# Row copies across a layer seam on two issuers, and an unfold ahead of a reciprocal

**Profiler page.** How to read it: one execution, slowest core, us unless ns; L and a number is a source line. 1 busy time by engine, 2 the same in 40 slices (tenths; PEclk the granted TensorE clock), 3 DMA queues, 4 the chain that set the end, 5 groups by cost and what they waited for, 6 DMA issues and landing times. The chain is left out here.

```text
span 977.0 us, 11874 instructions; the slowest of 8 cores (966.2 to 977.0 us)
## 1 busy us (share of the span) xinstructions
PE 809.5 (83%) x4236; PEld 630.2 (65%) x4236; DVE 680.1 (70%) x965; ACT 351.5 (36%) x519; POOL 313.1 (32%) x197
## 2 busy tenths in 40 slices
PE   0467799899968499999999999959599997899670
PEld 0355599899964388788778878848434442697460
DVE  3789997959634747887999875431369996267855
ACT  3468866939306714321222111112121111363330
POOL 0000000000000000277777777030068885033447
PEclk9989999899987599999999999979969999898875
DMA  9000000000035200000000000122054593201015
GB/s 191 0 1 1 1 2 1 1 1 1 1 82 123 46 1 1 0 1 1 1 1 0 1 1 22 45 70 85 1 135 87 147 112 48 96 1 36 1 35 137
DMA packets 32906, 37.05 MB, mean 38 GB/s; under 512 B 10737, under 2 KB 28497, under 8 KB 31218
## 3 DMA queue, kind: packets, MB, share of 16 engines
q1 hardware_dynamic: 30930, 35.82, 16.2%
q10 hardware_dynamic: 1920, 0.48, 0.3%
HBM read 25.91 MB, written 4.19 MB: 31 GB/s over the span
## 5 line engine op out<-in xcount | busy, mean ns | idle before, releaser
L1060 POOL TENSOR_TENSOR lines<-lines,PRE 128x1024 f32<-128x1024 f32 x64 | 157.3, 2458 | 122.8 <-DVE PRE L1161 116.4
L221 DVE TENSOR_TENSOR a_D<-a_iota,a_COORD 128x1024 f32<-128x1024 f32 x96 | 116.6, 1216 | 20.6 <-PE a_P L389 20.6
L314 ACT ACTIVATE a_D<-a_D 128x1024 f32<-128x1024 f32 x96 | 105.3, 1097 | 52.4 <-DVE a_D L221 52.2
L389 PE MATMUL a_P<-a_D 128*128 128x128 f32 x768 | 100.1, 283 | 25.1 <-DVE a_D L539 22.3
L389 PEld LDWEIGHTS a_P<-a_D 128*128 128x128 f32 x768 | 92.7, 194 | 39.7 <-DVE a_D L539 33.5
L1054 POOL MEMSET lines<- 128x1152 f32 x2 | 2.1, 1058 | 324.0 <-POOLq L58 324.0
L1161 DVE SCALAR_TENSOR_TENSOR PRE<-b_P,b_b3m,b_Y 128x1024 f32<-128x1024 f32 x64 | 81.8, 1281 | 29.2 <-PE b_P L1038 29.1
L944 PE MATMUL b_P<-b_G,b_W0P 128*128 128x512 f32 x288 | 92.8, 410 | 6.3 <-ACT b_W0P L849 6.3
L1740 DVE TENSOR_TENSOR WP<-d_P,g_G 128x512 f32<-128x512 f32 x144 | 90.7, 683 | 4.8 <-PE d_P L1678 3.6
L406 PE MATMUL a_P<-lines,a_XT 128*128 128x128 f32 x768 | 89.2, 280 | 4.5 <-ACT lines L320 3.1
L406 PEld LDWEIGHTS a_P<-lines,a_XT 128*128 128x128 f32 x768 | 88.7, 197 | 5.6 <-issue 5.6
(11 more groups left out here) (304 smaller groups left out, 1269.5 us busy)
## 6 DMA issues: line engine op xcount, KB each, us to landing
WP<-in_w_pairs_dram SPq DMA_DIRECT2D x4, 2080.0 KB, 11.2
a_D<-in_x_dram SPq DMA_DIRECT2D x8, 512.0 KB, 12.6
lines<-in_x_dram SPq DMA_DIRECT2D x8, 512.0 KB, 14.5
lines<-lines SPq DMA_DIRECT2D x128, 32.0 KB, 4.9
out_dram<-lines SPq DMA_DIRECT2D x8, 512.0 KB, 3.6
WP<-in_pairs_dram SPq DMA_DIRECT2D x8, 384.0 KB, 9.0
g_WT<-WP SPq DMA_DIRECT2D x24, 72.0 KB, 4.2
PRE<-in_pairs_dram SPq DMA_DIRECT2D x4, 384.0 KB, 5.6
```

The lines of the kernel that those rows point to most:

```text
L221: return nc.vector.tensor_tensor(D[:, g % UN], bc(iota[:, :].unsqueeze(1).unsqueeze(1), [128, 2, GR, 128]), bc(COORD[:, :, at:at + GR].uns ...
L314: nc.scalar.activation(flat(g), flat(g), ACT.Abs).then_inc(abs_ready, 1)
L389: mm = nc.tensor.matmul(P[:, ROWS[g % 4], 128 * r:128 * r + 128], D[:, g % UN, 0, r, :], D[:, g % UN, 1, r, :], start=True, stop=True)
L1060: nc.gpsimd.tensor_tensor(pair(T, p), pair(T, p), PROD[:, (p * ADDS + t - 1) % NS], ALU.add).then_inc(added, 1)
```

**Starting point.**

| | us |
|---|---|
| median of the timed runs (980.86 to 982.33) | 981.6 |
| profiled execution's own time | 978.78 |
| its span, slowest core (core 4) | 977.0 |
| spans of the 8 cores | 966.2 to 977.0 |
| TensorE busy, of the span | 809.5 (83%) |
| VectorE busy | 680.1 (70%) |
| ScalarE busy | 351.5 (36%) |
| GpSimd busy | 313.1 (32%) |
| one reciprocal of VectorE (16 of them) | 3.348 |
| TensorE busy between 850 and 915 us | 64.54 of 65 |
| TensorE busy between 824 and 835 us | 0.01 of 11 |

**Computes.**

```python
def dht2(x):                                   # 128 x 128 images
    y = jnp.einsum('bimn,gn->bimg', x, cas_col)
    return jnp.einsum('mf,bimn->bifn', cas_row, y)
...
def _L3_conv_ref(x, weights1, weights2):
    cos_part = dht2(x)
    sin_part = dht2(jnp.flip(x, axis=(-2, -1)))
    phase = jnp.arctan2(sin_part, cos_part)
    out_dht = jnp.zeros((b, cout, s1, s2), dtype=x.dtype)
    out_dht = out_dht.at[:, :, :m1, :m2].set(compl_mul2d(cos_part[:, :, :m1, :m2], weights1))
    out_dht = out_dht.at[:, :, -m1:, :m2].set(compl_mul2d(cos_part[:, :, -m1:, :m2], weights2))
    y = idht2(out_dht)
    return y * jnp.cos(phase)
...
x = x + _L2_conv_ref(_gn(x), ...)   # layer 2: filters per pixel, 9 taps
x = x + _L3_conv_ref(_gn(x), ...)   # layer 3: Hartley transform, 64 channels, 16 x 16 modes mixed
```

**Modification.** Layer 2's copies of the last two tiles (14 and 15) are split: SyncE issues those of image half 0, ScalarE those of half 1, ahead of its square of that tile. These 16 copies count on a semaphore of their own, `last_rows`, that outlives the phase; SyncE waits only for the copies of tiles 0 to 13 at the phase's end, and TensorE waits for the others in layer 3, ahead of its first matmul. In layer 3 VectorE's `unfold` in slot 11 stands ahead of the reciprocal of that slot, `inverse1` moves from slot 11 to slot 12, three rounds of `inverse2` and `finish` stand in slots 13 to 15, and the fourth follows the loop.

```diff
+        def rows_out(issuer, n, h):
+            issuer.wait_ge(acc_ev, n + 1)
+            for r in range(TR * n, TR * n + TR):
+                issuer.dma_start(XY[HR * h + r:HR * h + r + 1, :, :], T[64 * h:64 * h + 64, r, :]
+                                 ).then_inc(rows_loaded if n < NT - 2 else last_rows, 16)
...
-                sp.wait_ge(acc_ev, n + 1)
-                for r in range(TR * n, TR * n + TR):
-                    for h in range(2):
-                        sp.dma_start(XY[HR * h + r:HR * h + r + 1, :, :], T[64 * h:64 * h + 64, r, :]).then_inc(rows_loaded, 16)
-            sp.wait_ge(rows_loaded, 16 * W)
+                for h in range(1 if n >= NT - 2 else 2):
+                    rows_out(sp, n, h)
+            sp.wait_ge(rows_loaded, 16 * 2 * TR * (NT - 2))
...
             for n in range(NT):
+                if n >= NT - 2:
+                    rows_out(act, n, 1)
                 square(n)
...
-    ROUNDS = (12, 13, 14, 15)
+    ROUNDS = (13, 14, 15)
...
+            pe.wait_ge(last_rows, 16 * 4 * TR)
             firsts = 0
...
-                if i == MIXES + 6:
+                if i == MIXES + 7:
                     inverse1()
                 if i in ROUNDS:
                     inverse2(ROUNDS.index(i))
+            inverse2(3)
...
-                if 1 <= i < NG - 1:
-                    invert(i - 1)
                 if i == MIXES + 6:
                     unfold()
-                if i in ROUNDS and i < NG - 1:
+                if i >= 1:
+                    invert(i - 1)
+                if i in ROUNDS:
                     for j in range(4 * ROUNDS.index(i), 4 * ROUNDS.index(i) + 4):
                         finish(j)
-            invert(NG - 2)
-            finish(NG - 4)
             invert(NG - 1)
-            for j in range(NG - 3, NG):
+            for j in range(NG - 4, NG):
                 finish(j)
```

More of the change, by code:

```diff
@@ L1507, in _, with layer2_apply @@
                                        ).then_inc(edges_ready, 1)
-def layer2_apply(nc, R, WP, image, ahead, totals):
+def layer2_apply(nc, R, WP, image, ahead, totals, last_rows):
     NAP = S2 + 1
@@ L1747, in _, with layer2 @@
             total(NT - 1)
-def layer2(nc, R, BS, norm, WP, ident, gsum, ahead, totals, PRE, pre_loaded, k):
+def layer2(nc, R, BS, norm, WP, ident, gsum, ahead, totals, last_rows, PRE, pre_loaded, k):
     with ExitStack() as ctx:
@@ L1758, in layer2 @@
         layer2_small(nc, R, BS, norm, WP, image, PRE, pre_loaded, k)
-        layer2_apply(nc, R, WP, image, ahead, totals)
+        layer2_apply(nc, R, WP, image, ahead, totals, last_rows)
 NM = 16
@@ L1793, in mix_weights, with layer3 @@
     return NPAIR * b + first + (HM if part else 0), 1 if part == 2 else HM
-def layer3(nc, R, tables, gsum, totals, PRE, out, k, stored):
+def layer3(nc, R, tables, gsum, totals, last_rows, PRE, out, k, stored):
     CG = 4
@@ L2355, in program @@
         pre_loaded = nc.alloc_semaphore(name="pre_loaded")
+        last_rows = nc.alloc_semaphore(name="last_rows")
         layer1(nc, R, stat, BS, norm, gsum, PRE, pre_loaded, k)
@@ L2365, in program @@
         ahead += [(WP[:, CHP * n:CHP * n + CHP], k["w_pairs"][:, CHP * n:CHP * n + CHP]) for n in range(NCH - 1)]
-        layer2(nc, R, BS, norm, WP, ident, gsum, ahead, totals, PRE, pre_loaded, k)
-        layer3(nc, R, (WP, cas2, casup, csum, cinv1, ident), gsum, totals, PRE, out[0], k, stored)
+        layer2(nc, R, BS, norm, WP, ident, gsum, ahead, totals, last_rows, PRE, pre_loaded, k)
+        layer3(nc, R, (WP, cas2, casup, csum, cinv1, ident), gsum, totals, last_rows, PRE, out[0], k, stored)
 NCORES = 8
```

**Outcome.** The edit cost 1.9% of the run time.

The changed kernel took 1,002.18 us against 983.02 us before, medians of the timed runs: ratio 1.019, 95% interval 1.016 to 1.022. It is 19 us slower where 16 us less were forecast.

The account below looks back on a forecast made before the run. The prediction took SyncE's row copies to bound the seam, and VectorE's reciprocals and GpSimd's additions of x the tail. Gains of 4 + 12 = 16 us off 981.6 gave 965.5 us, range 960 to 972.

Parts of the forecast that it names:

- the tail: Layer 3 from the unfold to the end: unfold first, finishing and GpSimd's additions of x start sooner; 12 us gained.
- the term of the seam: Between layers 2 and 3: two issuers let TensorE start at about 831 instead of 834.99 us; 4 us gained.
- 4 copies left for the last tile: At the seam: each of two issuers has these left, at 0.70 us each, all issued by about 827 us.
- One step of the tail: At the kernel's end: GpSimd's additions of x set the end, and VectorE's own last additions are then hidden.
- The way to the other side: Weight load beside the last rows holds them: layer 3 starts 7 us later, tail's gain falls to 4 us; 985 us.

**Why the prediction was wrong.**

The forecast was 965.5 us, 16 us less: 4 us at the seam of the layers and 12 us in the tail. The measured time is 1,002.18 us, 19 us more.

**The main cause: the order in which the row copies write partitions.** Each copy writes 32 KB into one partition. The kernel before issued a row's two halves in turn, 64 partitions apart; the changed one issues four rows of one half and then four of the other, so four copies in a row write four neighbouring partitions. That order alone, put into the kernel before, took 1,021.78 us against 982.31 us (1.041, interval 1.032 to 1.050); the changed kernel with only the old order put back took 974.75 us (0.990, interval 0.987 to 0.994). The writes make it, not the reads: with reads in runs and the target halves in turn 981.74 us, with the reads in turn and the targets in runs 1,014.04 us (one profiled execution each).

**How it becomes time.** A tile of layer 2 is ready every 6.25 us (totals at 807.25, 813.50 and 819.76 us on the slowest core of the kernel before) and has eight copies of 32 KB, 42 GB/s. Between 745 and 765 us, early in the copying, the DMA engines of the slowest core moved 49 GB/s in the kernel before and kept up; in the changed kernel they moved 30 GB/s and fell behind. Two weight loads that SyncE issued behind the waiting copies then landed after 36.3 us instead of 14.1 (medians), and SyncE was held up to 12.60 us at one issue of a later copy, where the usual one takes 0.597 us. On that core it had 46 copies left at 814.56 us, 8 us before the last total. TensorE can't begin layer 3 until they land, so what no compute engine waited for while the copies ran beside the tiles comes out whole at the seam: 39.0 us instead of 11.5 (medians of the cores).

**The step that failed is the term of the seam.** The prediction took SyncE to be up with the tiles, so that with two issuers each has "4 copies left for the last tile" at "0.70 us" a copy, and TensorE to start 4.5 us after the last issue as before. That pace (18 copies in 12.61 us, a wait of SyncE for a tile among them) and that distance were read from the kernel before and carried over to an order that the diff had changed: two loops had changed places in a helper, and the prediction read them as the same copies, for tiles 0 to 13 too. It counted 4 us gained where 27.4 were lost.

With the old order put back the split gains 1.7 us (9.8 instead of 11.5), not 4, so the step missed there as well. The issuing went as forecast: in the medians of the cores the last issue ended 3.4 us after the last total's start, instead of 7.1. But the last copy landed 9.8 us after it, instead of 10.1. Two issuers won 0.3 us at the landing; the rest came from the wait that moved into layer 3, as TensorE now starts 0.04 us after the last landing instead of 1.4. From the last issue to TensorE's start it was 6.5 us, where 4.5 had been assumed. Why these copies took longer to land was not tried.

**The tail went about as forecast in the profiles.** The unfold ahead of the reciprocal, the later inverse and three rounds instead of four in the loop gained 10.8 us in the changed kernel (4.2 up to the unfold, a reciprocal of 3.35 us among it, and 6.6 after it), for 12 expected. By the timed medians the kernel with the old order put back gained 7.6 us in all, seam and tail together; its profiled execution was its fastest. One step of the tail held on some cores only: VectorE's own last additions were to be hidden behind GpSimd's. On the slowest core of the changed kernel they were, ending at 991.44 us, GpSimd's at 997.43. On two of its eight cores, and on five of eight with the old order put back, one of them took 8.25 us (below); on the slowest core with the old order they ended at 960.04 us, GpSimd's at 958.17. In the kernel before VectorE's had been the last as well, at 971.95 us, where the prediction let GpSimd's, at 970.09, set the end.

**The way to the other side was named with the wrong mechanism.** It had a weight load, started beside the last rows, hold them, at 985 us. In the changed kernel that load was issued at 863.74 us, 0.04 us before TensorE's first matmul, so there were no rows left for it to hold; the two loads delayed in layer 2 stood behind the rows themselves. With the old order put back it does run beside the last rows (issued at 827.05 us, TensorE's start at 831.10), and that kernel is still faster than before.

Nor is the loss one of TensorE's clock: from the first matmul of layer 3 to the unfold, the changed kernel's cores took 82.7 us in the median, with one reciprocal of 3.35 us less in it, and the kernel before 86.9. Two of its cores did lose there. The slowest took 92.7 us, at a mean granted clock of 0.79 between 880 and 945 us, and another 90.2 us, at 0.78 between 880 and 930 us; the slowest core of the kernel before had 0.92 between 850 and 915 us. These means lie between the clock's two levels, 1.2 and 2.4 GHz.

The gain of the rest and the loss of the order add up: -10.8 in the tail + 27.4 at the seam = 16.6 us in the medians of the cores, for the 19.2 measured between the medians of the slowest core's time.

**What to carry to other kernels.**

When a diff moves copies into a helper, compare the order of the issues, not only their number and issuer: read off the target partitions of consecutive copies, as if they were a loop order. For small copies that each fill one partition, the targets of consecutive copies matter: here 8 or 64 partitions apart was fast, neighbours were slow and 32 apart the slowest of all. And a second issuer here brought the last issue forward by 3.7 us but the last landing by 0.3. The slice row of DMA shares and the time to landing showed the trouble some 80 us before any compute engine waited for it.

**What the runs showed of the hardware.**

**Targets that share a path.** With targets in turn 32 partitions apart, all eight copies of a tile in partitions 4k to 4k + 3 and 4k + 32 to 4k + 35, the DMA engines of the slowest core moved 28 GB/s between 745 and 765 us, when the row copies had them nearly to themselves. With runs of four neighbours they moved 30 GB/s in the changed kernel, with runs of four targets 8 apart 48, and 49 in the kernel before, with targets 64 apart in turn; in these two the copies kept up with their issues. Between 738 and 835 us the median copy landed after 24.9, 21.3, 3.7 and 4.9 us in these four. The Trainium skill, SBUF — State Buffer, section "Door 1: The DMA port swizzle", says that bits 4 to 2 and bit 6 of a partition's number choose its DMA port, that partitions differing only in the other bits share one, and gives 27.2 GB/s a port. The orders measured here agree: by its rule 8 apart and 64 apart change the port, neighbours in an aligned four and 32 apart don't, and the 28 GB/s lie close to its figure. No run here looked at the ports themselves.

**An addition of 8.25 us.** In the changed kernel with the copies' old order put back, slowest core, VectorE's additions of two operands in on-chip memory stand in its timeline beside GpSimd's:

```profile
950.47 8.25 DVE L2139 TENSOR_TENSOR lines<-lines 128x512 f32<-128x512 f32 x1
958.64 0.67 DVE L2136 TENSOR_TENSOR lines<-lines,f_P 128x512 f32<-128x512 f32 x1
959.35 0.69 DVE L2139 TENSOR_TENSOR lines<-lines 128x512 f32<-128x512 f32 x1
```

```profile
950.81 7.36 POOL L2216 TENSOR_TENSOR lines<-lines 128x512 f32<-128x512 f32 x6
```

The same addition takes 0.69 us alone and 8.25 us beside six additions of GpSimd in a row; it ends 0.55 us after them. In the kernel before it took 3.38 us on the slowest core, beside a row of two (2.52 us). The Trainium skill, SBUF — State Buffer, section "Who interferes with whom", says that such an instruction of VectorE with two operands there contends with one of GpSimd that reads there, by an exclusive lock. The trace agrees in that VectorE's addition ended only after GpSimd's, and shows more: it was held through the whole row of six, not through one.

It is not always so. On five of the eight cores of this run it took 8.25 us, and on the other three 0.91 to 0.94 us, though it started as long before GpSimd's row on all of them (0.31 to 0.35 us). In the changed kernel itself two cores of eight had the long one, and the slowest had the short one:

```profile
988.82 0.94 DVE L2134 TENSOR_TENSOR lines<-lines 128x512 f32<-128x512 f32 x1
```

```profile
989.15 8.28 POOL L2211 TENSOR_TENSOR lines<-lines 128x512 f32<-128x512 f32 x6
```

There GpSimd's row took 8.28 us instead of 7.36. What decides which of the two engines is held was not tried.
